# A two-layer graph network on one core: the list of non-loop edges built by a dense pack and a pick, its histogram taken over 98 tiles, the weight products formed behind layer one

## The chip, the core and the metric

The program runs on one core of a Trainium2 chip. The metric is the device time of that core in microseconds (us), the median of a few executions. Its engines are TensorE (PE, with the weight loads PEld beside it), VectorE (DVE), ScalarE (ACT), GpSimd (POOL) and SyncE (SP). Each has its own instruction queue, and they meet at semaphores.

## The reference

```
x: 50000 x 128 float32;  src, dst: 62500 indices, sorted by dst
# 6250 random pairs in both directions, and one self-loop for each node
deg_out, deg_in = counts of src, dst
layer(h, W, b) = relu(segment_sum((h * rsqrt(deg_out))[src], dst) * rsqrt(deg_in) @ W + b)
x1  = layernorm(x + layer(layer(x, W1, b1), W2, b2))
e   = relu([x1[src], x1[dst]] @ We1 + be1) @ We2 + be2
agg = segment_sum(e, dst)
x2  = x1 + relu([x1, agg] @ Wn1 + bn1) @ Wn2 + bn2
out = layernorm(x1 + x2)
```

50,000 of the 62,500 edges are the self-loops, which the kernel handles as dense work; 12,500 are non-loop edges whose rows must be gathered.

## The kernel before

Nodes are cut into G = 98 groups of 512, and each group into two halves of 256 (HN), which gives T = 196 node tiles. Three phases (`for s in range(3)`) go over the 98 groups: s = 0 and s = 1 are the two layers, s = 2 the edge and node networks. Between two phases every engine waits in `tables_complete` until the table that the phase before wrote (hs_tab, x_tab) is in memory.

For each node tile the phases need its non-loop edges, up to SLOTS = 128, packed into 128 slots. Such an edge is one number, a key: source index plus 65,536 times the place of its destination in the tile. Building these lists, the degrees and some small tables is the preamble, the subject of the change:

1. Check (`_`, the block of each engine). ScalarE's queue writes two DRAM tables of overlapping 484-wide windows of src and dst (`win_tab`, lines 1471 and 1472). VectorE counts where each group begins; GpSimd fetches for each group and half the window that holds its edges (line 1392); VectorE marks non-loop edges that belong to the half and forms keys (lines 1438 to 1449). A sum on TensorE and `regular_i` (line 1459) choose between the fast path and a general one.
2. Keys (`fast_vector`, lines 838 and 842). 16 rounds of MAX8 and MATCH_REPLACE8 on a 484-wide row for each half pull out 128 keys, 8 at a time. TensorE turns them; VectorE unpacks indices (`sidx`, `didx`, `dcode`, `srow`, `scol`) and signals `slots_set`, which lets GpSimd start the gathers of s = 0 (line 825, 196 of them, into the tile `early`).
3. Degrees. `places(h)` and `degrees_in(h)` (lines 883 and 1208) give the in-degrees. The out-degrees are a histogram: for each of the 196 node tiles VectorE writes two one-hot tiles (`hots`, lines 878 and 879, four buffers) and TensorE adds their product into the tile pA (`hist`, line 1203).
4. Tail. VectorE: out-degree and its reciprocal, the counts split in two, in-degree and its reciprocal, their transposes, bias parts, root parts (lines 899 to 931), and then, with TensorE, the weight products (`we2T`, `wes`, `wf`, `vrow`, `vparts`, lines 934 to 945), which only s = 2 reads. SyncE's queue stores root parts (line 714), loads `bdiag` (line 720), and loads the row codes of the first groups (`kT`, line 755), after which s = 0 starts on TensorE (lines 1282 and 1265).

`step(ins)` issues a VectorE instruction and waits for its end before the next.

Of the kernel before, what the change touches and what calls it, by code (L numbers as in the profile page):

```python
# [6 lines left out]
BF16 = mybir.dt.bfloat16  # L7
# [5 lines left out]
P = 128  # L13
# [3 lines left out]
def gnn(nc, x, src, dst, W1, b1, W2, b2, We1, be1, We2, be2, Wn1, bn1, Wn2, bn2, out):  # L17
# [5 lines left out]
    B = 4  # L23
# [7 lines left out]
    with ExitStack() as ctx:  # L31
# [46 lines left out]
        deg_in = sb("deg_in", [P, G * B])  # L78
# [103 lines left out]
        WIN = HN + SLOTS  # L182
        CS = 100
        CW = WIN + CS
        CL = (E - CW) // CS + 1
        KEY = 1 << 16

        win_tab = [nc.dram_tensor(f"win_tab{k}", [CL + 1, CW], I32, kind="Internal").ap() for k in range(2)]
# [13 lines left out]
        below = sb("below", [EP, 5, 2, G], BF16)  # L202
        onesb = sb("onesb", [P, P], BF16)
        first_win = sb("first_win", [P, 2])
        first_i = sb("first_i", [P, 2], I32)
        my_first = sb("my_first", [P, 2])

# [5 lines left out]
        win_i = [halved(within(2 * CW, I32)) for k in range(2)]  # L213
        win_f = [halved(within(2 * CW)) for k in range(2)]
        wa, wb = halved(within(2 * CW)), halved(within(2 * CW))
# [15 lines left out]
        late = sb("late", [P, 7, GN])  # L231
        hp = late[:, :, :].rearrange("p k n -> p (k n)")[:, 0:G * 32].bitcast(BF16).rearrange("p (g q) -> p g q", g=G)
# [45 lines left out]
        ranked = own("ranked"); rank_off = own("rank_off"); win_built = own("win_built"); below_set = own("below_set")  # L278
        counted = own("counted"); first_set = own("first_set"); win_in = own("win_in"); checked = own("checked"); check_sum = own("check_sum")
# [7 lines left out]
        class Phase:  # L287
            def __init__(self, s):
# [20 lines left out]
                self.scaled = own(f"scaled_{s}")  # L309
# [4 lines left out]
                self.rsum = own(f"rsum_{s}")  # L314
                self.radd = own(f"radd_{s}")
                self.hid = own(f"hid_{s}")
                self.hidact = own(f"hidact_{s}")
                self.outp = own(f"outp_{s}")
                self.posted = own(f"posted_{s}")
                self.rooted = own(f"rooted_{s}")  # L320
                self.recip = own(f"recip_{s}")
                self.inverted = own(f"inverted_{s}")
# [374 lines left out]
        def fast_sync(sp):  # L697
            sp.wait_ge(rows_set, 1)
            sp.dma_start(srow_tab, srows16[0:G, :, :].rearrange("g h n -> g (h n)")).then_inc(rows_saved, 16)
            for s in range(3):  # L700
# [3 lines left out]
                if s == 0:  # L704
# [5 lines left out]
                    sp.wait_ge(root_parts, 3)  # L710
# [11 lines left out]
                if s == 1:  # L722

                    sp.wait_ge(f_deg16, 4)
# [69 lines left out]
        def fast_pool(pool):  # L794

            for r in range(4):
                nc.gpsimd.memset(fr[r][:, :, :], 0.0).then_inc(f_clean, 1)
                nc.gpsimd.memset(fn[r][:, :], 0.0).then_inc(f_clean, 1)
            nc.gpsimd.memset(early_flat[:, 12 * CW:], 0.0).then_inc(f_clean, 1)
# [7 lines left out]
            pool.wait_ge(f_clean, 9)  # L807
# [21 lines left out]
        def fast_vector(dve, n):  # L829
# [6 lines left out]
            for k in range(SLOTS // 8):  # L836
                for h in range(2):
                    last = nc.vector.max(keys[0:G, h, 8 * k:8 * k + 8], wa[0:G, h, :])
                step(last)
                if k < SLOTS // 8 - 1:  # L840
                    for h in range(2):
                        last = nc.vector.match_replace(wa[0:G, h, :], keys[0:G, h, 8 * k:8 * k + 8], wa[0:G, h, :], -1.0)
                    step(last)
            dve.sem_inc(keys_set, 1)
# [6 lines left out]
            SHR, SHL, AND = ALU.logical_shift_right, ALU.logical_shift_left, ALU.bitwise_and  # L851

# [21 lines left out]
            def hots(t, k):  # L874

                wait(dve, f_hist, t - 3)
                of = bass.ds(t, 1)
                nc.vector.tensor_scalar(hot[k % 2][:, k // 2, :], iota_b[:, 0:P], srow[:, :, :].rearrange("p h g -> p (h g)")[:, of], None, ALU.is_equal)
                nc.vector.tensor_scalar(hotc[k % 2][:, k // 2, :], iota_c[:, :], scol[:, :, :].rearrange("p h g -> p (h g)")[:, of], None, ALU.is_equal).then_inc(f_hot, 1)
# [7 lines left out]
            dve.wait_ge(f_clean, 9)  # L887
# [18 lines left out]
            dve.wait_ge(f_in, 2)  # L906
            step(nc.vector.tensor_scalar(deg_in[:, :], pD[0][:, 0:G * B], 1.0, None, ALU.add))
            nc.vector.reciprocal(ndst[:, :], deg_in[:, :]).then_inc(f_recip, 1)
            dve.wait_ge(f_degt, 1)
            for c in range(4):  # L910
                m = min(P, G * B - c * P)
                nc.vector.tensor_copy(degT16[0:m, c, :], pB[0][0:m, c * P:(c + 1) * P]).then_inc(f_deg16, 1)

            dve.wait_ge(f_norm, 2)
            nc.vector.tensor_tensor(nboth[:, :], nsrc[:, :], ndst[:, :], ALU.mult).then_inc(both_set, 1)
# [7 lines left out]
            dve.wait_ge(root_set, 4)  # L923
            for rows, cols in ((P, slice(0, 3)), (G * B - 3 * P, slice(3, 4))):
                part = [rparts[k][0:rows, cols, :] for k in range(3)]
                rest = rootT[0:rows, cols, :]
                step(nc.vector.tensor_copy(part[0], rest))
                step(nc.vector.tensor_tensor(rest, rest, part[0], ALU.subtract))
                step(nc.vector.tensor_copy(part[1], rest))
                step(nc.vector.tensor_tensor(rest, rest, part[1], ALU.subtract))  # L930
                step(nc.vector.tensor_copy(part[2], rest))
            dve.sem_inc(root_parts, 3)
            dve.wait_ge(f_fuse_pe, 1)
            nc.vector.tensor_copy(we2T[:, :], pB[1][:, 0:D])
            nc.vector.tensor_tensor(wes[:, :], we1a[:, :], we1b[:, :], ALU.add).then_inc(f_fuse, 1)
            dve.wait_ge(f_fuse_pe, 2)
            nc.vector.tensor_copy(wf[:, :], pB[1][:, 128:128 + D])
            step(nc.vector.tensor_copy(vrow[:, :], pB[1][0:1, 256:256 + D]))

            for v, row in enumerate((vrow, be1r)):  # L940
                step(nc.vector.tensor_copy(vparts[:, 0 + v, :], row[:, :]))
                step(nc.vector.tensor_tensor(vres[:, 0, :], row[:, :], vparts[:, 0 + v, :], ALU.subtract))
                step(nc.vector.tensor_copy(vparts[:, 2 + v, :], vres[:, 0, :]))
                step(nc.vector.tensor_tensor(vres[:, 1, :], vres[:, 0, :], vparts[:, 2 + v, :], ALU.subtract))
                step(nc.vector.tensor_copy(vparts[:, 4 + v, :], vres[:, 1, :]))
            dve.sem_inc(f_parts, 1)
            dve.wait_ge(f_norm, 2)
# [149 lines left out]
        def fast_scalar(act):  # L1097
            act.wait_ge(f_recip, 1)
            nc.scalar.activation(nsrc[:, :], nsrc[:, :], ACT.Sqrt).then_inc(f_norm, 1)  # L1099
            act.wait_ge(f_recip, 2)  # L1100
            nc.scalar.activation(ndst[:, :], ndst[:, :], ACT.Sqrt).then_inc(f_norm, 1)
            act.wait_ge(f_norm, 2)
            act.wait_ge(f_degt, 1)
            act.wait_ge(f_deg16, 4)
            for c in range(4):
                m = min(P, G * B - c * P)
                nc.scalar.activation(rootT[0:m, c, :], pB[0][0:m, c * P:(c + 1) * P], ACT.Sqrt).then_inc(root_set, 1)
# [88 lines left out]
        def fast_tensor(pe):  # L1196
            pe.wait_ge(keys_set, 1)
# [13 lines left out]
            for k in range(4):  # L1211
                hist(k, k, start=k == 0)
            degrees_in(1)
            with pe.Fori(0, (T - 4) // 8 - 1) as i:
                for k in range(8):
                    hist(8 * i + (4 + k), k % 4)
            for k in range(8):
                hist(T - 8 + k, k % 4, stop=k == 7)
            pe.wait_ge(f_recip, 2)
            for c in range(4):  # L1220
                m = min(P, G * B - c * P)
                last = nc.tensor.transpose(pB[0][0:m, c * P:(c + 1) * P], deg_in[:, c * P:c * P + m], ident[:, :])
            last.then_inc(f_degt, 1)
            pe.wait_ge(loaded, 16 * LOADS)
# [9 lines left out]
            for s in range(3):  # L1234
                ph = phases[s]
                if s:
                    tables_complete(pe, s - 1)
# [283 lines left out]
```

## Time and profile before

| | |
|---|---|
| median of 3 runs | 1524.48 us (1524.09 to 1526.42) |
| profiled execution, its own time | 1521.91 us |
| its span | 1520.2 us |
| granted TensorE clock, mean | 0.969 |

The profile is of one execution. Its span starts at the first instruction and ends at the last; 1.7 us of the execution's own time lie around it. Idle time of an engine counts only where something on the path to the end waits for it.

### The profile page before, as it was taken

How to read it: one execution, taken by the hardware profiler on the slowest of the kernel's cores; microseconds unless marked ns; L12 is line 12 of the kernel's file. 1: busy time of each engine (PE TensorE's matmuls, PEld its weight loads, DVE VectorE, ACT ScalarE, POOL GpSimd, SP SyncE). 2: the span in 40 equal slices, each digit the busy share in tenths (PEclk: the TensorE clock that was granted, in tenths of full speed). 3: DMA queues.
4: the chain of work that ended last, by engine and by line, in shares of the span. 5: the costliest groups of instructions: out<-in, count | busy, mean ns of one | idle time of the engine just before them, and what ended most of it. 6: DMA issues, size and time to landing. Idle time of an engine off the chain costs nothing.

```text
span 1520.2 us, 37498 instructions
## 1 busy us (share of the span) xinstructions
PE 1273.0 (84%) x7865; PEld 940.0 (62%) x7865; DVE 1232.8 (81%) x4705; ACT 954.1 (63%) x2653; POOL 868.3 (57%) x825
## 2 busy tenths in 40 slices
PE   0028838999999967877878849999999999999997
PEld 0022206777888756666666637777777777777774
DVE  4989977888888849999999947877777777777776
ACT  0000005777777758777777737777777777777776
POOL 1557777774000037777677557766666666666660
PEclk9999869999999999999999979999999999999998
DMA  4001125676656658888888823333333333333332
GB/s 117 0 8 26 26 49 164 214 214 204 188 190 186 196 172 253 266 263 264 263 265 264 256 81 95 108 106 106 111 110 105 104 106 104 106 106 105 111 107 72
DMA packets 156302, 220.01 MB, mean 145 GB/s; under 512 B 45380, under 2 KB 61688, under 8 KB 156256
## 3 DMA queue, kind: packets, MB, share of 16 engines
q1 hardware_dynamic: 129608, 190.52, 39.6%
q0 software_dynamic: 25344, 26.61, 7.3%
q10 hardware_dynamic: 1304, 2.41, 0.5%
q14 instruction: 35, 0.29, 0.1%
q8 instruction: 11, 0.18, 0.1%
HBM read 166.97 MB, written 80.45 MB: 163 GB/s over the span
## 4 chain that ended last, share of the span: by engine, by line
PE 65%; DVE 18%; issue 6%; ACT 4%; DMA 4%; SPq 1%; DVEq 1%; ACTq 1%; POOL 0%; POOLq 0%
PE pA L1251 8%; PE pD L1331 6%; PE pB L1298 6%; PE pC L1337 6%; PE pC L1339 6%; PE pB L1293 5%; PE pA L1265 4%; PE pC L1251 4%; PE pB L1303 3%; PE pB L1304 3%; PE pA L1273 3%; PE pA L1274 3%; DVE fst L1023 3%; PE pA L1203 2%; DVE fhot L1006 2%
## 5 line engine op out<-in xcount | busy, mean ns | idle before, releaser
L825 POOL DMA_INDIRECT early<-in_x_dram,sidx x196 | 213.3, 1088 | 85.0 <-issue 71.0
L825 POOL DMA_INDIRECT ga<-hs_tab,sidx x100 | 116.0, 1160 | 234.7 <-DMA hs_tab<-go 188.2
L1293 PEld LDWEIGHTS pB<-w,aT 128*128 128x128 f32 x1568 | 206.1, 192 | 23.3
L1293 PE MATMUL pB<-w,aT 128*128 128x128 f32 x1568 | 206.7, 275 | 0.0
L1131 ACT COPY aT<-pA 128x512 f32<-128x512 f32 x196 | 114.8, 586 | 89.3 <-PE pA L1251 84.1
L825 POOL DMA_INDIRECT ga<-x_tab,sidx x100 | 101.2, 1012 | 92.6 <-issue 70.1
L1083 DVE TENSOR_TENSOR aT<-pC,early 128x512 f32<-128x512 f32 x98 | 67.8, 692 | 88.2 <-PE pC L1251 88.2
L825 POOL DMA_INDIRECT late<-hs_tab,sidx x96 | 109.1, 1136 | 41.2 <-issue 41.2
L825 POOL DMA_INDIRECT late<-x_tab,sidx x96 | 96.9, 1009 | 62.4 <-issue 62.1
L1119 ACT ACTIVATE go<-early,fnm,frs 128x128 f32<-128x128 f32 x300 | 125.8, 487 | 1.9 <-DVE fnm L999 1.9
L825 POOL DMA_INDIRECT ga<-x_tab,didx x100 | 104.9, 1049 | 30.5 <-issue 30.2
L1119 ACT ACTIVATE late<-early,fnm,frs 128x128 f32<-128x128 f32 x288 | 120.9, 487 | 0.8 <-DVE fnm L999 0.7
L825 POOL DMA_INDIRECT late<-x_tab,didx x96 | 98.3, 1024 | 29.3 <-issue 29.3
L1192 ACT ACTIVATE mT<-pC,bn1c 128x512 f32<-128x512 f32 x98 | 67.3, 687 | 69.6 <-PE pC L1341 69.6
L1157 ACT ACTIVATE z<-pB,ndst 128x128 f32<-128x128 f32 x392 | 109.9, 361 | 1.4 <-PE pB L1293 1.4
L1331 PE MATMUL pD<-wn,mT 128*128 128x128 f32 x784 | 103.7, 276 | 0.8 <-ACT mT L1192 0.8
L1298 PE MATMUL pB<-xT,wes 128*128 128x512 f32 x196 | 101.4, 600 | 1.2 <-ACT early L1135 1.2
L1099 ACT ACTIVATE nsrc<-nsrc 128x392 f32<-128x392 f32 x1 | 0.5, 529 | 159.3 <-DVE nsrc L900 159.3
L1337 PE MATMUL pC<-xT,wn1a 128*128 128x512 f32 x196 | 100.4, 594 | 0.0
L1339 PE MATMUL pC<-aT,wf 128*128 128x512 f32 x196 | 100.1, 592 | 0.0
L1331 PEld LDWEIGHTS pD<-wn,mT 128*128 128x128 f32 x784 | 95.3, 192 | 2.6 <-ACT mT L1192 1.5
L986 DVE BATCH_NORM_STATS2 fst<-early 128x6 f32<-128x128 f32 x392 | 85.5, 281 | 3.3
(224 smaller groups left out, 3615.1 us busy)
## 6 DMA issues: line engine op xcount, KB each, us to landing
early<-in_x_dram SPq DMA_DIRECT2D x97, 256.0 KB
hs_tab<-go SPq DMA_DIRECT2D x50, 256.0 KB
gx<-hs_tab SPq DMA_DIRECT2D x50, 256.0 KB
x_tab<-go SPq DMA_DIRECT2D x50, 256.0 KB, 3.1
gx<-x_tab SPq DMA_DIRECT2D x50, 256.0 KB
gx<-in_x_dram SPq DMA_DIRECT2D x49, 256.0 KB
out_dram<-go SPq DMA_DIRECT2D x49, 256.0 KB, 2.5
late<-in_x_dram SPq DMA_DIRECT2D x48, 256.0 KB
```

The costliest lines, as they stand in the source:

```text
L825: nc.gpsimd.indirect_dma_start(out=dest, out_offset=None, in_=(x, hs_tab, x1_tab)[s][:, :], in_offset=bass.IndirectOffsetOnAxis(ap=index, ...
L986: last = nc.vector.bn_stats(fst[g.r][:, i, :], fy[g.r][:, i, :])
L1083: nc.vector.tensor_tensor(aT[g.b][:, :], pC[0][:, :], fs[g.b][:, :], ALU.add).then_inc(ph.radd, 1)
L1119: last = nc.scalar.activation(fo[g.r][:, i, :], fy[g.r][:, i, :], ACT.Identity, scale=frs[g.r][:, i:i + 1], bias=fnm[g.r][:, i:i + 1])
L1131: nc.scalar.copy(aT[g.b][:, :], pA[g.b][:, :]).then_inc(ph.evacuated, 1)
L1157: last = nc.scalar.activation((fo[g.r] if s == 0 else z[g.b])[:, i, :], pB[g.b][:, i * D:(i + 1) * D], ACT.Relu, scale=(nboth if s == 0 el ...
L1251: last = nc.tensor.matmul(halves(dest, h), rows[:, h, :], ones_of[:, h, :].rearrange("p (i q) -> p i q", i=B), start=first and h == 0, sto ...
L1293: last = nc.tensor.matmul(pB[g.b][:, i * P:(i + 1) * P], aT[g.b][:, i * P:(i + 1) * P], (w1 if s == 0 else w2)[:, :], start=False, stop=i ...
L1298: nc.tensor.matmul(pB[0][:, :], wes[:, :], xT[g.b][:, :], start=True, stop=True)
L1331: last = nc.tensor.matmul(pD[g.b][:, i * P:(i + 1) * P], mT[g.b][:, i * P:(i + 1) * P], wn2[:, :], start=True, stop=True)
L1337: nc.tensor.matmul(pC[1][:, :], wn1a[:, :], xT[g.b][:, :], start=True, stop=False)
L1339: nc.tensor.matmul(pC[1][:, :], wf[:, :], aT[g.b][:, :], start=False, stop=False)
```

## The change

- Check. The window tables and their fetches go. VectorE works on 125 rows of 500 edges as loaded: the end of each node tile that closes with its last node's self-loop is found by arithmetic, spread over 197 columns and summed over rows by TensorE, which gives for each of the 196 tiles where its non-loop edges start and how many they are.
- Keys. Each row is two halves of 250 edges. 10 rounds pull out up to CAP = 80 non-loop edges of each half. Their rows are shifted to their place within 128 (seven conditional shifts, one for each bit), and TensorE joins them into 98 dense tiles of 128 edges (`dense`). For each node tile TensorE picks the two dense tiles that hold its edges, and seven more conditional shifts bring its first edge to slot 0.
- Histogram. It goes over the 98 dense tiles (`hrow`, `hcol`) and no longer over 196 node tiles, written out without a loop, 24 of them ahead of the second `degrees_in`.
- Tail. The in-degree and its reciprocal come first and do not wait for the histogram; transposes and root parts are single 512-wide instructions; `nboth` comes behind the root parts.
- Weight products. They are in a function `fuse`, called by VectorE and TensorE after s = 0 (TensorE waits for the result of group 97 first). TensorE waits for them at s = 1 and no longer at s = 0.
- GpSimd clears `early` whole (25,088 columns, before 19,280) and some tiles ahead of the check.

```diff
-            for k in range(SLOTS // 8):
+            for k in range(CAP // 8):
                 for h in range(2):
-                    last = nc.vector.max(keys[0:G, h, 8 * k:8 * k + 8], wa[0:G, h, :])
+                    last = nc.vector.max(ck[:, h, 8 * k:8 * k + 8], key[:, h, :])
                 step(last)
-                if k < SLOTS // 8 - 1:
+                if k < CAP // 8 - 1:
                     for h in range(2):
-                        last = nc.vector.match_replace(wa[0:G, h, :], keys[0:G, h, 8 * k:8 * k + 8], wa[0:G, h, :], -1.0)
+                        last = nc.vector.match_replace(key[:, h, :], ck[:, h, 8 * k:8 * k + 8], key[:, h, :], -1.0)
                     step(last)
...
+            width = CAP
+            for b, shift in enumerate(SHIFTS):
+                width += shift
+                a, moved = run[b % 2], run[(b + 1) % 2]
+                for h in range(2):
+                    last = nc.vector.tensor_scalar(kept[:, h, 0:width], a[:, h, PAD:PAD + width], nbit[0:EP, h, b:b + 1], None, ALU.mult)
+                step(last)
+                for h in range(2):
+                    last = nc.vector.scalar_tensor_tensor(moved[:, h, PAD:PAD + width], a[:, h, PAD - shift:PAD - shift + width], bit[0:EP, h, b:b + 1],
+                                                          kept[:, h, 0:width], ALU.mult, ALU.add)
+                step(last)
+            dve.sem_inc(rows_placed, 1)
...
+            dve.wait_ge(tiles_picked, 1)
+            width = HN
+            source = pB[0][0:G, :].rearrange("p (h n) -> p h n", h=2)
+            for b in range(6, -1, -1):
+                shift = SHIFTS[b]
+                width = SLOTS + shift - 1
...
-            for k in range(4):
-                hots(k, k)
+            for t in range(24):
+                hots(t, t % 4)
             dve.wait_ge(f_in, 1)
             places(1)
-            with dve.Fori(0, (T - 4) // 8) as i:
-                for k in range(8):
-                    hots(8 * i + (4 + k), k % 4)
-
-            dve.wait_ge(loaded, 16 * LOADS)
-            dve.wait_ge(f_hist, T)
+            for t in range(24, NC):
+                hots(t, t % 4)
+
+            dve.wait_ge(f_in, 2)
+            step(nc.vector.tensor_scalar(deg_in, pD[0][:, 0:G * B], 1.0, None, ALU.add))
+            nc.vector.reciprocal(ndst[:, :], deg_in).then_inc(f_recip, 1)
+            dve.wait_ge(f_hist, NC)
...
-            act.wait_ge(f_deg16, 4)
-            for c in range(4):
-                m = min(P, G * B - c * P)
-                nc.scalar.activation(rootT[0:m, c, :], pB[0][0:m, c * P:(c + 1) * P], ACT.Sqrt).then_inc(root_set, 1)
+            act.wait_ge(f_deg16, 1)
+            nc.scalar.activation(rootT, pB[0][:, :].rearrange("p (c q) -> p c q", c=4), ACT.Sqrt).then_inc(root_set, 1)
...
+            def fuse():
+                pe.wait_ge(loaded, 16 * LOADS)
+                pe.wait_ge(phases[0].result, G)
+                nc.tensor.transpose(pB[1][:, 0:D], we2[:, :], ident[:, :]).then_inc(f_fuse_pe, 1)
+                pe.wait_ge(f_fuse, 1)
+                nc.tensor.matmul(pB[1][:, 128:128 + D], we2T[:, :], wn1b[:, :], start=True, stop=True)
+                nc.tensor.matmul(pB[1][0:1, 256:256 + D], be2c[:, :], wn1b[:, :], start=True, stop=True).then_inc(f_fuse_pe, 1)
...
+                if s == 1:
+                    fuse()
                 if s:
                     tables_complete(pe, s - 1)
+                if s == 1:
+                    pe.wait_ge(f_parts, 1)
...
-            pool.wait_ge(first_set, 1)
-            pool.wait_ge(win_built, 64)
-            for k in range(2):
-                for h in range(2):
-                    nc.gpsimd.indirect_dma_start(out=win_i[k][0:G, h, :], out_offset=None, in_=win_tab[k][:, :],
-                                                 in_offset=bass.IndirectOffsetOnAxis(ap=first_i[0:G, h:h + 1], axis=0)).then_inc(win_in, 16)
+            for b, shift in enumerate(SHIFTS):
+                nc.gpsimd.memset(powers[:, b:b + 1], shift).then_inc(consts, 1)
```

On VectorE, between the branch into the fast path and the turned keys, the kernel before has nothing but rounds on 484-wide rows (the first and the last of them):

```order
L838 MAX keys<-early 98x8 x2
L842 MATCH_REPLACE early<-keys,early 98x484 x2
...
L842 MATCH_REPLACE early<-keys,early 98x484 x2
L838 MAX keys<-early 98x8 x2
L846 CAST kT<-pA 128x196
```

After the change the same place holds, behind ten rounds, the unpacking, the shifts and the pick (in these rows xT holds the edge keys, late the shifted rows, mT integer scratch and pB the picked tiles):

```order
L883 MAX xT<-xT 125x8 x2
L887 MATCH_REPLACE xT<-xT 125x250 x2
...
L906 SCALAR_TENSOR_TENSOR late<-xT 125x2x80
L912 TENSOR_SCALAR late<-late,nbit 125x81 x2
L915 SCALAR_TENSOR_TENSOR late<-late,bit 125x81 x2
...
L930 COPY ga<-pC 98x128
L932 TENSOR_SCALAR ga<-pC 128x98
...
L948 TENSOR_SCALAR late<-pB,nbit 98x191 x2
L951 SCALAR_TENSOR_TENSOR late<-pB,bit,late 98x191 x2
```

So six rounds are gone and every row of a round is 234 columns narrower, and 28 pairs of shift instructions and some thirty small instructions stand behind them.

On TensorE, from the turned keys to the first product of s = 0, the kernel before has the in-degree products, 196 histogram products and the weight products:

```order
L1199 MATMUL pA<-ident,keys 128x98 x2
L1208 MATMUL pD<-hi,late 64x4 x98
L1203 MATMUL pA<-hotc,hot 128x392 x4
L1208 MATMUL pD<-hi,late 64x4 x98
...
L1203 MATMUL pA<-hotc,hot 128x392 x8
L1222 MATMUL pB<-ident,deg_in 128x128 x3
L1222 MATMUL pB<-ident,deg_in 8x128
L1225 MATMUL pB<-ident,we 128x128
L1227 MATMUL pB<-wn1b,we2T 128x128
L1228 MATMUL pB<-wn1b,be2c 1x128
```

and the changed one has:

```order
L1321 MATMUL pA<-ident,keys 128x98 x2
L1330 MATMUL pD<-hi,late 64x4 x98
L1325 MATMUL pA<-hotc,hot 128x392 x24
L1330 MATMUL pD<-hi,late 64x4 x98
L1325 MATMUL pA<-hotc,hot 128x392 x74
L1340 MATMUL pB<-ident,deg_in 128x128 x4
L1405 MATMUL pC<-hotc,hot 128x392
```

The histogram is 24 + 74 products in place of 196, and the three products on the weights have left the place.

## Rows read from the trace of the kernel before

**Rows 1.** The page's 40 slices: TensorE's busy tenths and its granted clock in tenths.
```profile
PE   0028838999999967877878849999999999999997
PEclk9999869999999999999999979999999999999998
```

**Rows 2.** Windows: length, then busy PE, PEld, DVE, ACT, POOL (instructions), PEclk, DMA share, GB/s.
```profile
43.36:84.41 41.05, 0.00 (x0) 0.00 (x0) 40.01 (x92) 1.13 (x1) 21.75 (x20) 1.00 0.00 0
90.91:200.51 109.60, 84.74 (x392) 30.13 (x392) 100.44 (x397) 0.00 (x0) 87.05 (x75) 0.89 0.10 23
200.51:236.79 36.28, 7.70 (x26) 3.24 (x26) 23.59 (x65) 2.90 (x10) 27.73 (x29) 0.53 0.35 86
236.79:548.63 311.84, 307.31 (x2042) 247.23 (x2042) 260.15 (x866) 234.51 (x780) 98.26 (x94) 1.00 0.62 193
```

**Rows 3.** Timeline of the check, 0 to 44 us: start, length, engine, line, instruction.
```profile
9.73 0.42 DVE L1416 CAST code<-src_i 125x500 f32<-125x500 int32 x1 [2.74 <-DMA dst_i<-in_dst_dram]
23.36 1.17 POOL L1392 DMA_INDIRECT early<-win_tab,first_i  x1 [19.90 <-DMA win_tab<-in_dst_dram]
30.57 1.24 DVE L1438 CAST early<-early 98x968 f32<-98x968 int32 x2 [14.05 <-DMA early<-win_tab,first_i]
32.93 0.85 DVE L1442 TENSOR_SCALAR early<-early,my_first 98x484 f32<-98x484 f32 x2
33.81 1.17 DVE L1444 SCALAR_TENSOR_TENSOR early<-early 98x968 f32<-98x968 f32 x1
35.01 1.17 DVE L1445 SCALAR_TENSOR_TENSOR early<-early 98x968 f32<-98x968 f32 x1
40.50 0.16 DVE L1450 TENSOR_TENSOR check<-check 98x1 f32<-98x1 f32 x1
40.88 0.16 DVE L1452 SCALAR_TENSOR_TENSOR check<-check,off 98x1 f32<-98x1 f32 x1
43.36 1.23 DVE L838 MAX8 keys<-early 98x8 f32<-98x484 f32 x2 [1.06 <-issue]
```

**Rows 4.** Timeline, the second round's MAX8, and GpSimd's clear beside it.
```profile
45.24 16.16 POOL L799 MEMSET early<- 128x19280 f32 x1
...
46.02 1.23 DVE L838 MAX8 keys<-early 98x8 f32<-98x484 f32 x2
```

**Rows 5.** Timeline of the histogram on VectorE, and one of its waits.
```profile
117.36 0.50 DVE L878 TENSOR_SCALAR hot<-iota_b,srow 128x128 bf16<-128x128 bf16 x1 [4.81 <-PE pA L1203]
199.67 0.31 DVE L879 TENSOR_SCALAR hotc<-iota_c,scol 128x392 bf16<-128x392 f16 x1
200.51 0.57 DVE L899 TENSOR_SCALAR deg_out<-pA 128x392 f32<-128x392 f32 x1 [0.52 <-PE pA L1203]
```

**Rows 6.** Timeline of the tail, from the transposes to the row codes.
```profile
210.10 0.87 DVE L912 CAST degT<-pB 128x128 bf16<-128x128 f32 x4 [1.21 <-PE pB L1222]
217.01 0.21 DVE L927 CAST code<-code 8x128 bf16<-8x128 f32 x1
218.43 5.96 SPq L714 DMA_DIRECT2D root_tab<-code  x12
218.49 0.29 DVE L934 COPY we2T<-pB 128x128 f32<-128x128 f32 x1
223.39 0.21 DVE L945 CAST vparts<-vres 1x128 bf16<-1x128 f32 x1
230.38 0.29 DVE L1054 TENSOR_SCALAR hot<-kT,iota_p 128x256 bf16<-128x256 bf16 x1 [6.78 <-DMA kT<-srow_tab]
```

**Rows 7.** One line's instructions (L825): the gathers of s = 0, nanoseconds min/median/max, first and last start.
```profile
L825 POOL DMA_INDIRECT early<-in_x_dram,sidx x196: 992/999/7172, 90.7 to 362.0; - x196
```

**Rows 8.** Timeline between s = 0 and s = 1.
```profile
546.38 2.25 ACT L1157 ACTIVATE go<-pB,deg_out 128x128 f32<-128x128 f32 x8 [0.52 <-PE pB L1293]
552.50 0.25 SPq L730 DMA_DIRECT2D vpart_tab<-vparts  x1
556.12 1.09 PE L1265 MATMUL pA<-ident,gx 128*128 128x128 f32 x4 [8.67 <-DMA ga<-hs_tab,sidx]
```

More of the change, by code:

```diff
@@ L181, in gnn @@
         T = 2 * G
[L182 to L185, printed above, removed]
         KEY = 1 << 16
-        win_tab = [nc.dram_tensor(f"win_tab{k}", [CL + 1, CW], I32, kind="Internal").ap() for k in range(2)]
+        EH = ET // 2
+        CAP = 80
+        EN = E - N
+        NC = -(-EN // P)
+        PAD = P // 2
+        WIDE = PAD + P + CAP
+        SHIFTS = [1 << b for b in range(7)]
+        assert NC == G and EH < HN and T * HN >= N > (T - 1) * HN and N % HN
         vpart_tab = nc.dram_tensor("vpart_tab", [6, D], BF16, kind="Internal").ap()
@@ L794, in fast_pool @@
         def fast_pool(pool):
[L796 to L799, printed above, removed]
+            nc.gpsimd.memset(early_flat, 0.0).then_inc(f_clean, 1)
             for t in fd:
@@ new lines, in fast_vector @@
+            width = HN
[3 more added lines that the diff above has]
+                width = SLOTS + shift - 1
+                moved = slid[b % 2]
+                for h in range(2):
+                    last = nc.vector.tensor_scalar(stay[:, h, 0:width], source[:, h, 0:width], nbit[0:G, h, b:b + 1], None, ALU.mult)
+                step(last)
+                for h in range(2):
+                    last = nc.vector.scalar_tensor_tensor(moved[:, h, 0:width], source[:, h, shift:shift + width], bit[0:G, h, b:b + 1],
+                                                          stay[:, h, 0:width], ALU.mult, ALU.add)
+                step(last)
+                source = moved
@@ L844, in fast_vector @@
+            for h in range(2):
+                last = nc.vector.scalar_tensor_tensor(keys[0:G, h, :], iota_c[0:G, 0:SLOTS], sg[0:G, 2 + h:3 + h], source[:, h, 0:SLOTS], ALU.is_lt, ALU.mult)
+            step(last)
+            step(nc.vector.tensor_scalar(keys[0:G, :, :], keys[0:G, :, :], -1.0, None, ALU.add))
             dve.sem_inc(keys_set, 1)
@@ L922, in fast_vector @@
             dve.sem_inc(bias_parts, 1)
[L923 to L945, printed above, removed]
@@ L1433, in _ @@
-            step(nc.vector.tensor_tensor_reduce(out=edge_f[0][:, :], in0=rank[:, :], in1=loop[:, :], scale=1.0, scalar=0.0,
-                                                op0=ALU.mult, op1=ALU.add, accum_out=check[0:EP, 0:1]))
-            dve.wait_ge(win_in, 64)
-            for k in range(2):
-                last = nc.vector.tensor_copy(win_f[k][0:G, :, :], win_i[k][0:G, :, :])
-            step(last)
-            nc.vector.tensor_tensor(wa[0:G, :, :], win_f[0][0:G, :, :], win_f[1][0:G, :, :], ALU.not_equal)
@@ L1452, in _ @@
-            step(nc.vector.scalar_tensor_tensor(check[0:G, 1:2], check[0:G, 5:6], float(SLOTS), off1[0:G, :], ALU.is_gt, ALU.add))
+            nc.vector.scalar_tensor_tensor(ends, end_i, float(HN - 1), loop[:, :], ALU.is_equal, ALU.mult)
+            step(nc.vector.scalar_tensor_tensor(packed, edge_f[1][:, :], 63.0, edge_at, ALU.mult, ALU.add))
+            for h in range(2):
+                half = slice(h * EH, (h + 1) * EH)
+                last = nc.vector.scalar_tensor_tensor(key[:, h, :], ends[:, half], 1.0, packed[:, half], ALU.mult, ALU.mult, accum_out=endv[0:EP, h:h + 1])
```

282 lines of the change are left out of this document (192 added, 90 removed).

## The prediction

> **What bounds the kernel now.** I read the page's slices first. TensorE is busy to nine tenths or more from the seventh or eighth slice on, apart from a stretch in the middle, and hardly at all before the fourth [rows 1]: the preamble is the part in which TensorE does not set the pace. The windows give its stages. In the 41.05 us of the keys VectorE is busy for 40.01 and TensorE for nothing; in the 109.60 us of the degrees VectorE is busy for 100.44; from 200.51 to 236.79, the tail, nothing is busy for long; then s = 0 runs for 311.84 us with TensorE busy for 307.31 [rows 2]. So up to 200 us the path is VectorE's queue, then a chain through SyncE's stores and loads, and every microsecond taken from it moves all three phases forward whole. The timeline gives what VectorE waits for in the check: the edge lists until 9.73 us, then 14.05 us for the window fetches, which GpSimd itself issued only after 19.90 us of waiting for the window tables [rows 3].
>
> **How instructions are priced.** Two linked VectorE instructions of a few columns start 0.19 us apart (40.50 to 40.88 is two of them). Linked ones of 968 columns with two operands start 1.20 us apart (33.81 to 35.01), so a column costs 1.04 ns over the 0.19. The pair of 484-column multiplications by a scalar takes 0.88 us with its link (32.93 to 33.81), which is 0.37 for the pair and 0.53 ns a column [rows 3]. These three prices carry the new code.
>
> **The check: -20.0, and -2.5 for its start.** Before, it lasts from 9.73 to 41.04 (40.88 + 0.16), 31.3 us; its last 2.3 us, to the first MAX8 at 43.36, stay [rows 3]. Changed, VectorE has ten instructions of 500 columns (0.19 + 0.52 = 0.71 each, 7.1), five of some 197 columns (0.39, 1.95) and about twelve narrow links (2.3): 11.3 us. TensorE's two sums lie beside the narrow ones. That is 20.0 less. The start is another matter: the edge lists arrived while ScalarE's queue was writing the window tables. With those gone they may land earlier; nothing shows by how much. One end is no gain. For the other, the nearest row is a transfer in the gap between phases, where TensorE starts 3.6 us after VectorE's table has been sent on (552.50 to 556.12) [rows 8]; lists asked for at about 1 us would then be there at about 5, a gain of 4.9. GpSimd's longer list of constants, 3 us more than before by its sizes, keeps it from that end. I take the middle, 2.5.
>
> **The keys: +3.7.** A round starts 2.66 us after the one before (43.36, 46.02) [rows 3, 4] and makes four passes of 484 columns. With 250 columns it makes four passes that are 234 shorter: 4 x 234 x 1.04 ns = 0.97, so 1.69 us. Nine of them and a last MAX8 pair (0.77) are 16.0 us. The seven shifts forward have widths that sum to 807, the seven back 1,016. Each is a multiplication pair and a two-operand pair: 28 x 0.37 + 1,823 x (1.06 + 2.08) ns = 10.4 + 5.7 = 16.1 us. The rest is three instructions of 500 columns (2.1), about twenty of 80 to 256 (0.33, 6.6), sixteen narrow links (3.0) and one trip to TensorE and back (1.0): 12.7. TensorE's packing products lie behind VectorE's work on the starts, the picking products behind the work on `hcol`. The sum is 44.8 us against 41.05 [rows 2]: what the narrower rounds save, the shifts take, and 3.7 more. The bounds: if MAX8 and MATCH_REPLACE8 cost as much at 250 columns as at 484, ten rounds are 25.2 us, +9.2; if they cost in proportion, 13.0, -3.0. The trace has one width only; I take the line by columns, because every other instruction lies on it. GpSimd's clear of `early` grows from 16.16 us [rows 4] by 25,088 / 19,280 to 21.0, and ends near 41 us, some 30 us ahead of `slots_set`; it would count only beyond that.
>
> The Trainium skill (VectorE: DVE Perf Modes, The TRN2 errata) says that a VectorE instruction on SBUF pays a fixed extra per instruction, and advises tiles of 512 elements or more. It speaks against this change, which puts some ninety narrow instructions where thirty wide pairs stood. The fixed part here is the 0.15 to 0.19 us of rows 3, and the trace agrees with it in kind; by the page's formula of 58 cycles at 0.96 GHz, some 0.06 us each, an estimate, the keys would come out about 10 us lower than my sum.
>
> **The histogram: -43.1.** From 117.36 to 199.98 VectorE writes the one-hot pairs of 188 tiles without a wait of note, 0.44 us a tile; TensorE waits for each [rows 5]. 98 tiles fewer are 43.1 us. Writing the loop out changes no instruction of a tile, and moving 24 tiles ahead of the second `degrees_in` moves the 4.81 us wait for TensorE [rows 5], but does not remove it, because there are four buffers either way.
>
> **The tail: -3.3.** In-degree and reciprocal come while the last product runs, so the 0.52 us wait for it goes [rows 5], and so does the 1.21 us wait for the transposes [rows 6]. The product `nboth` (392 columns, 0.19 + 0.41 = 0.6) goes behind the root parts. The separate split of the last eight rows (217.01 to 218.43, 1.42) goes; five wide instructions grow by 128 columns (0.47): 0.95. Together 3.3. ScalarE's single square root hides behind the bias parts. SyncE's chain from `root_parts` at 218.43 to the row codes at 230.38, 12 us [rows 6], stays.
>
> **The weight products: 0 there, +0.5 later.** On VectorE they take 5.1 us (218.49 to 223.60), but begin when SyncE has already been released (218.43) and end 6.8 us ahead of the next thing VectorE can do (230.38) [rows 6]. Removing them gives nothing. After s = 0 they begin with its last result at 548.63 (546.38 + 2.25), add a transpose (0.5) and 5.1 us, and end at about 554.3. SyncE wants them for `vpart_tab`, which it issued at 552.50, and its loads for s = 1 stand behind that: 1.8 us late. TensorE began at 556.12 on a gather, not on those loads [rows 8], and the next groups are paced by gathers too. Ends 0 and +2; I take 0.5.
>
> **Sum.** -2.5 - 20.0 + 3.7 - 43.1 - 3.3 + 0.5 = -64.7 us. The profiled execution's own 1521.9 becomes 1457.2; the median is 2.6 higher, so 1459.8. Phase s = 0 starts at about 171.5 instead of 236.79. Its gathers start at 90.7 - 18.8 = 71.9, and their last lands, 275 us on, near 347 [rows 7]; group 97 wants it near 477. The lead shrinks but stays.
>
> **The rivals.**
>
> *Dear narrow code* (keys at their upper bound, +9.2): 1469. For it: the one width in the trace. Against it: the line through all other instructions.
>
> *A lower TensorE clock in the in-degree products.* The granted clock averages 0.89 in the degrees window and 0.53 in the tail [rows 2]; it fell after TensorE had been working in the histogram. Now 24 histogram tiles come before the second set of in-degree products, which VectorE waits for (4.81 us). At 1.2 GHz that wait about doubles: +5, 1465; with both sets +10. Against it: the clock read 1.00 all through the 41 us in which TensorE did nothing [rows 2].
>
> The Trainium skill (TensorE: Matmul & The Clock Gate, Part 1) has an idle array fall to the lower level and start there; this trace's record of 1.00 in an idle stretch disagrees, but if the page were right both sets would already be priced at that level in rows 5, and this rival would give nothing.
>
> *The gathers decide* (slower than before). They are 1.39 us apart (271.3 / 195) [rows 7]. If they meet s = 0's transfers and stretch, s = 0 follows them once they pass (477 - 72) / 196 = 2.07 us apart; slower than before it gets from 2.4 on, and 2.5 gives about 1545. Against it: in the old run half of them ran beside s = 0, with no wait of TensorE to be seen (307.31 of 311.84 busy).
>
> *The general path is taken*, if a half row has over 80 non-loop edges or a tile over 128. The reference's inputs give at most 67 and 89. Its three passes over 500 edge tiles would cost at least two transfers of some 3 us each: over 9 ms more.
>
> **Chances.** Forecast, with its terms within their bounds, 0.73; narrow code dear 0.10; clock 0.08; better than 1449, through prices too high throughout, 0.06; gathers or general path 0.02; all that is left, about no change, 0.01. The likeliest case alone spans 1451 to 1468. The range takes in the two dear cases and most of the cheap one: 1449 to 1475. Faster by over 0.2% (3 us, what a measurement of this kernel can tell) 0.97, within 0.2% 0.01, slower 0.02.
>
> **What would show it.** The changed profile should have: the first MAX8 near 21 us; the rounds 1.7 us apart; the turned keys 45 us after the first MAX8; 98 histogram tiles at 0.44 us; root parts near 153 and s = 0's first products near 171; s = 0 itself 312 us long; s = 1's first product within 2 us of its old distance from s = 0's last result. It would be wrong if rounds stay near 2.6 us, if TensorE is waited for in the histogram, if s = 0 shows waits for `early`, or if the gap ahead of s = 1 grows by more than 2 us.

## The result, and the profile after

The changed kernel takes 1477.78 us (median of 4 runs, 1476.94 to 1478.48), against 1525.45 us for the kernel before, measured beside it (4 runs, 1524.09 to 1527.1). The ratio is 0.9693, with a 95% interval of 0.9676 to 0.9711. It is faster by 3.1%, where 4.2% was forecast, and it lies 2.8 us above the range (1449 to 1475). The profiled execution went from 1521.91 to 1477.16, that is -44.8 us where the sum said -64.7. Some 20 us of the forecast gain are missing. In the experiments below one run of the last kernel is left out of its median: 1480.9 us, at a mean granted clock of 0.926 where the other five had 0.961 to 0.967.

The page after, its span and the same slices as in [rows 1]:

```profile
span 1475.4 us, 36460 instructions
...
PE   1036389999999787877877499999999999999997
PEclk9997699999999899999999889999999999999999
```

TensorE is at work by the fourth slice now, but there is still a nearly empty stretch ahead of it. The windows after, with the columns of [rows 2]: the first two are the keys, cut at 41.26; then, behind 6.5 us of unpacking indices that are not shown, come the degrees (to the end of the last one-hot pair), the tail, s = 0, and the gap to s = 1.

```profile
20.33:41.26 20.93, 1.47 (x8) 1.38 (x8) 20.93 (x1) 1.11 (x1) 20.93 (x2) 1.00 0.00 0
41.26:86.65 45.39, 3.94 (x17) 3.39 (x17) 42.09 (x156) 0.00 (x0) 4.02 (x11) 1.00 0.00 0
93.16:159.20 66.04, 45.69 (x293) 20.22 (x293) 57.28 (x201) 0.00 (x0) 53.55 (x42) 0.84 0.09 22
159.20:192.21 33.01, 5.91 (x23) 2.48 (x22) 18.89 (x44) 2.76 (x7) 25.39 (x26) 0.59 0.37 96
192.21:504.18 311.97, 307.56 (x2042) 245.88 (x2042) 261.28 (x866) 234.53 (x780) 136.97 (x130) 1.00 0.69 196
504.18:513.05 8.87, 1.10 (x5) 0.55 (x6) 4.85 (x18) 0.00 (x0) 4.70 (x5) 0.62 0.42 128
```

The first window is the odd one. VectorE is busy for all of its 20.93 us, with one instruction. The timeline after shows which one, and what GpSimd does beside it:

```profile
7.47 0.42 DVE L1540 CAST code<-src_i 125x500 f32<-125x500 int32 x1 [7.47 <-DMA dst_i<-in_dst_dram]
...
20.23 21.01 POOL L827 MEMSET early<- 128x25088 f32 x1 [14.07 <-DVE regular_i L1583]
20.33 20.93 DVE L872 TENSOR_SCALAR row_base<-code 125x2 f32<-125x2 f32 x1 [1.05 <-issue]
41.29 0.45 DVE L873 TENSOR_SCALAR base<-row_base 125x2 f32<-125x2 f32 x1
41.78 1.17 DVE L875 TENSOR_SCALAR xT<-code,base 125x250 f32<-125x250 f32 x2
42.99 0.68 DVE L878 TENSOR_TENSOR xT<-xT,code 125x500 f32<-125x500 f32 x1
44.41 0.74 DVE L883 MAX8 xT<-xT 125x8 f32<-125x250 f32 x2
46.09 0.74 DVE L883 MAX8 xT<-xT 125x8 f32<-125x250 f32 x2
...
87.39 0.36 DVE L961 CAST kT<-pA 128x196 int32<-128x196 f32 x1 [0.74 <-PE pA L1321]
```

`row_base` has two columns and takes 20.93 us; the next instruction of the same size takes 0.45. It ends at 41.26 (20.33 + 20.93), GpSimd's clear of `early` at 41.24 (20.23 + 21.01). Nothing names a wait: the time is entered as busy time of VectorE. In the kernel before, the fast path began with MAX8 at 43.36, and the 16.16 us clear ran beside the rounds, which kept their pace of 2.66 us [rows 3, 4].

The rest after, from the timeline: places, the root parts' stores, the row codes, and the two rows that answer to those of `vpart_tab` and s = 1's start in [rows 8].

```profile
93.16 6.69 DVE L995 TENSOR_TENSOR late<-iota_b,dq 128x6272 bf16<-128x6272 bf16 x1
94.49 6.23 POOL L853 DMA_INDIRECT early<-in_x_dram,sidx  x1 [0.30 <-issue]
...
173.88 5.91 SPq L745 DMA_DIRECT2D root_tab<-code  x12
185.74 0.35 DVE L1161 TENSOR_SCALAR hot<-kT,iota_p 128x256 bf16<-128x256 bf16 x1 [11.42 <-DMA kT<-srow_tab]
...
509.64 0.24 SPq L761 DMA_DIRECT2D vpart_tab<-vparts  x1
513.05 1.09 PE L1388 MATMUL pA<-ident,gx 128*128 128x128 f32 x4 [7.05 <-DMA gx<-hs_tab]
```

VectorE's 33.01 us tail ends on the same chain through SyncE as before. The gap ahead of s = 1 is now ended by a load from SyncE's queue (`gx`), where it was a gather before.

### The profile page after: what moved, and what is told of

It is laid out like the page before. It is cut to its first block, busy times and chain, and to the rows that moved or that the text cites. A ratio compares the mean times of both kernels' runs of the same rounds, so it can differ in the third digit from the quotient of the medians.

```text
span 1475.4 us, 36460 instructions
## 1 busy us (share of the span) xinstructions
PE 1240.7 (84%) x7786; PEld 934.6 (63%) x7786; DVE 1202.7 (82%) x4569; ACT 954.2 (65%) x2650; POOL 874.4 (59%) x825
## 3 DMA queue, kind: packets, MB, share of 16 engines
q0 software_dynamic: 25088, 25.85, 7.3%
## 4 chain that ended last, share of the span: by engine, by line
PE 67%; DVE 20%; issue 5%; ACT 4%; DMA 2%; SPq 1%; DVEq 0%; ACTq 0%; POOL 0%; POOLq 0%
PE pA L1374 8%; PE pD L1454 6%; PE pB L1421 6%; PE pC L1460 6%; PE pC L1462 6%; PE pB L1416 5%; PE pA L1388 5%; PE pC L1374 4%; PE pB L1427 3%; PE pB L1426 3%; DVE fst L1130 3%; PE pA L1396 3%; PE pA L1397 3%; DVE early L1122 2%; DVE fhot L1113 2%
```

## The experiments

The first question was what holds `row_base`. One theory: GpSimd's memset and an instruction of VectorE with one tensor operand (a copy, a cast, or a `tensor_scalar`, whose other operand is a number or one value for each partition) exclude each other, and each waits until the other's instruction is over, whatever its size. Rival: something of VectorE's own at the entry of the new code (a slow first instruction after the branch) which happens to be as long.

**The clear moved beside the rounds.** GpSimd waits until VectorE is through its five first instructions.

```diff
+            pool.wait_ge(started, 1)
             nc.gpsimd.memset(early_flat, 0.0).then_inc(f_clean, 1)
...
             step(nc.vector.scalar_tensor_tensor(flat_key, loop[:, :], 0.0, flat_key, ALU.is_equal, ALU.mult))
+            dve.sem_inc(started, 1)
 
             for k in range(CAP // 8):
```

> The changed kernel, except that GpSimd waits with its clear of early until VectorE has done the five steps ahead of the rounds. Collision theory (a VectorE instruction in a two-port mode stands still while a GpSimd memset runs; MAX8 and MATCH_REPLACE8 do not): row_base takes 0.15 us, the rounds keep their 1.68 us beside the memset, the first small copy behind them stands for about 5 us until the memset of 21 us ends, and the small memsets behind it cost another 1 to 2; s = 0 starts some 14 to 15 us earlier than at 192.2, the execution takes about 1462.5. Rival (the first instruction behind the branch waits for its code to be loaded): row_base takes 21 us again and the time stays at 1477 or more.

Measured: 1465.39 us (one run; before 1526.57 beside it). The timeline:

```profile
20.59 0.17 DVE L874 TENSOR_SCALAR row_base<-code 125x2 f32<-125x2 f32 x1 [1.05 <-issue]
23.15 21.01 POOL L829 MEMSET early<- 128x25088 f32 x1 [17.00 <-DVEq L882]
24.87 0.74 DVE L886 MAX8 xT<-xT 125x8 f32<-125x250 f32 x2
26.55 0.74 DVE L886 MAX8 xT<-xT 125x8 f32<-125x250 f32 x2
...
39.09 5.10 DVE L893 CAST place_i<-place 125x2 int32<-125x2 f32 x1
```

`row_base` takes 0.17 us. The rounds run beside the same 21.01 us clear at their 1.68 us, and the first copying instruction after them, a cast of two columns, now stands 5.10 us until the clear ends (44.16 and 44.19). So the stall moves with the clear, and the slow-entry rival falls. s = 0 begins at 177.7 instead of 192.21, 14.5 us earlier, as expected; the one run's time is 3 us above the expected 1462.5.

**The clear in pieces of 512 columns**, at the old place:

```diff
-            nc.gpsimd.memset(early_flat, 0.0).then_inc(f_clean, 1)
+            for c in range(49):
+                nc.gpsimd.memset(early_flat[:, 512 * c:512 * (c + 1)], 0.0).then_inc(f_clean, 1)
```

> The changed kernel with the clear of early as 49 memsets of 512 columns and not one. If the port is held for one instruction, VectorE's waiting instruction gets in behind a piece (0.5 us): each of the five steps ahead of the rounds waits up to one piece, 1 to 3 us in all, the rest as in the run beside the rounds, and the execution takes 1459 to 1462. If the port is not given up between back-to-back memsets, row_base stands for 21 us again: 1477. Code loading: 1477 as well.

Measured: 1463.46 us (one run). The timeline:

```profile
20.50 0.43 DVE L873 TENSOR_SCALAR row_base<-code 125x2 f32<-125x2 f32 x1 [1.06 <-issue]
21.46 1.17 DVE L876 TENSOR_SCALAR xT<-code,base 125x250 f32<-125x250 f32 x2
22.67 0.68 DVE L879 TENSOR_TENSOR xT<-xT,code 125x500 f32<-125x500 f32 x1
```

The clear is as large and lies beside the same instructions, but no step beside the pieces is held for longer than about one of them each time: `row_base` is at 0.43 us instead of 0.17, and the pair on 250 columns at 1.17 instead of 0.61 with GpSimd idle. The instruction with two tensor operands takes 0.68 us in both cases. So it is not the sum of GpSimd's work that sets the stall but the length of its instruction at hand. The short waits add up: s = 0 begins at 175.3, 3.3 us later than with no clear on GpSimd (172.0, below), and the time is 1.5 us above what was expected.

**The same stall put into the kernel before.** Two probes put one two-column instruction ahead of the rounds: the first with one tensor operand, the second with two. The third puts both among the rounds, as the diff shows. Their results are used by nothing.

```diff
                 step(last)
+                if k == 1:
+                    step(nc.vector.tensor_tensor(fc[0][:, :], tile_first[:, 0, 0:2], tile_first[:, 1, 0:2], ALU.add))
+                if k == 3:
+                    step(nc.vector.tensor_scalar(fc[0][:, :], tile_first[:, 0, 0:2], 1.0, None, ALU.add))
```

> The kernel before with one more VectorE instruction ahead of the rounds: a tensor_scalar on two columns (its result is not used). Collision theory: the probe starts as GpSimd's ten small memsets and the clear of 16.16 us run, and stands until these end, near 61.4 us; the rounds start 17 to 18 us later, and the execution takes about 1540. Code loading, or any other cause tied to the changed program: the probe costs 0.2 us, 1522 to 1527.

> The same probe as a tensor_tensor with two operands in SBUF on two columns. If any instruction that reads through the second port collides, it stands like the other one: 1540. If only the doubled read of one operand does, it costs 0.2 us: 1522 to 1527. In the changed kernel's trace two-operand instructions of full length ran beside GpSimd's small memsets, so I lean to the second.

> The kernel before with two probes that do land beside its long clear of early (16.16 us): a two-column tensor_tensor behind the second MAX8 pair and a two-column tensor_scalar behind the fourth; the results are not used. The earlier probes met a memset of 0.5 us only. If VectorE's doubled read stands until the GpSimd memset at hand has ended, the tensor_tensor costs 0.2 us and the tensor_scalar stands from about 52.5 to 61.4 us, some 9 us; the execution takes about 1533. If only the changed program has the stall, 1522 to 1527.

Measured: 1524.64 and 1523.73 us (one run each; before 1526.57 beside them), and 1533.98 us for the third (one run; before 1521.87, median of 11). The first expectation missed: the stall was to bring about 1540. The probe met a short memset that stands ahead of the long one, as its timeline shows:

```profile
44.16 0.52 POOL L797 MEMSET ga<- 128x512 f32 x1 [15.00 <-DVE regular_i L1460]
44.27 0.44 DVE L836 TENSOR_SCALAR fc<-tile_first 128x2 f32<-128x2 f32 x1 [1.06 <-issue]
```

It stood until that instruction ended (44.68 and 44.71) and was through before the long one began at 46.14. That is what the pieces showed, but here it left the theory without its large case. The second probe met the same short memset, and with two tensor operands it was not held:

```profile
42.88 0.52 POOL L797 MEMSET ga<- 128x512 f32 x1 [14.95 <-DVE regular_i L1460]
42.98 0.16 DVE L836 TENSOR_TENSOR fc<-tile_first 128x2 f32<-128x2 f32 x1 [1.06 <-issue]
```

The third probe gives the large case, in the timeline:

```profile
45.29 16.16 POOL L799 MEMSET early<- 128x19280 f32 x1
47.33 0.16 DVE L841 TENSOR_TENSOR fc<-tile_first 128x2 f32<-128x2 f32 x1
52.84 8.64 DVE L843 TENSOR_SCALAR fc<-tile_first 128x2 f32<-128x2 f32 x1
```

In the middle of one clear, the instruction with two tensor operands takes 0.16 us, and the one with a single tensor operand stands 8.64 us, to within 0.03 us of the clear's end (61.45 and 61.48). s = 0 begins 8.8 us later than in the kernel before (245.6 against 236.79); the single run's time is 12.1 us longer, and where the other 3 us arise is not shown. So the stall is bound to neither the new code nor the longer clear. The kernel before was free of it because only MAX8 and MATCH_REPLACE8 ran beside the clear.

**The clear on ScalarE.** The engine is idle there.

```diff
-            nc.gpsimd.memset(early_flat, 0.0).then_inc(f_clean, 1)
...
+            for c in range(7):
+                nc.scalar.activation(early_flat[:, 3584 * c:3584 * (c + 1)],
+                    ones[:, 0:1].to_broadcast([P, 3584]), ACT.Identity, scale=0.0).then_inc(f_clean, 1)
```

> The changed kernel with early cleared by ScalarE, idle there, in seven activations of 3,584 columns. VectorE meets only GpSimd's small memsets (4 us from 20.2 us on): each of its first instructions waits up to 0.6 us, 1 to 2 us in all. s = 0's first product at 172 to 173 us and not at 192.2; the execution 19 to 20 us below the changed kernel, 1457 to 1459. If ScalarE's writes held VectorE up as well, row_base would stand again: 1477.

Measured: 1458.83 us (median of 4 runs, 1457.37 to 1459.94), ratio to before 0.9584 (0.9570 to 0.9598). The timeline:

```profile
20.39 0.43 DVE L871 TENSOR_SCALAR row_base<-code 125x2 f32<-125x2 f32 x1 [1.06 <-issue]
21.50 21.66 ACT L1205 ACTIVATE early<-ones 128x3584 f32<-128x3584 f32 x7
```

Twenty-one microseconds of clearing on ScalarE hold nothing of VectorE's. s = 0 begins at 172.0, where the forecast had 171.5, against 192.21 in the changed kernel. The profiled execution takes 1458.31 us where the changed kernel's took 1477.16. So the 20 us that were missing lie ahead of s = 0 and come back there (20.2); 18.9 of them are left at the end of the execution.

**The weight products back ahead of s = 0**, with the clear on ScalarE, is that last kernel with one part of the change undone, on VectorE as shown and likewise on TensorE:

```diff
             for s in range(3):
                 ph = phases[s]
-                if s == 1:
+                if s == 0:
                     fuse()
```

> As the run before it (ScalarE clears), and the weight products back ahead of s = 0. My step: in the tail they lie inside VectorE's wait of 11.4 us for the row codes, so s = 0 starts at the same time, and the gap ahead of s = 1 is 7.5 us and not 8.9: 0 to 1.5 us faster than the run before it. Rival (their move is worth their 5 us): s = 0 starts up to 5 us later, and the time is 3 to 5 us longer.

Measured: 1458.80 us (1457.49 to 1459.69), ratio 0.9581 (0.9567 to 0.9595): the same as the kernel above. s = 0 begins at 171.8, against 172.0. Its gap ahead of s = 1 is 7.6 us, and a gather ends it, as in the kernel before:

```profile
488.74 0.36 SPq L779 DMA_DIRECT2D gx<-hs_tab  x1
492.15 1.09 PE L1387 MATMUL pA<-ident,gx 128*128 128x128 f32 x4 [8.82 <-DMA ga<-hs_tab,sidx]
```

With the products behind s = 0 (the kernel above) the gap is 8.7 us, about 1 us longer, and s = 1 is 2 us shorter (336.2 against 338.2), so that s = 2 begins within 1 us in both. Their place is worth nothing measurable.

**The histogram over 196 node tiles**, written out in the new way, with the clear on ScalarE: the change without its fewer tiles.

```diff
-                nc.vector.tensor_scalar(hotc[k % 2][:, k // 2, :], iota_c[:, :], hcol[:, t:t + 1], None, ALU.is_equal).then_inc(f_hot, 1)
+                nc.vector.tensor_scalar(hotc[k % 2][:, k // 2, :], iota_c[:, :], scol[:, :, :].rearrange("p h g -> p (h g)")[:, t:t + 1], None, ALU.is_equal).then_inc(f_hot, 1)
...
-            for t in range(24, NC):
+            for t in range(24, T):
```

> The changed kernel with early cleared by ScalarE, and the histogram back over the 196 node tiles (written out, srow and scol in place of hrow and hcol). The prediction's step: VectorE sets 0.44 us for each tile, so 98 more cost 43.1 us, s = 0 starts at about 215 and not at 172, and the execution takes about 1501. If code without a loop or the place of the second in-degree products had a part in the gain, the cost is not 43: above 46 or below 40.

Measured: 1504.43 us (1504.33 to 1504.53; before 1523.12), ratio 0.988 (0.9852 to 0.9909). s = 0 begins at 215.2, 43.2 us later than with 98 tiles (172.0). The second halves of the one-hot pairs, in this kernel (count, nanoseconds min/median/max, first and last start):

```profile
L990 DVE TENSOR_SCALAR hotc<-iota_c,scol x196: 306/312/485, 80.2 to 181.7; 128x392 bf16<-128x392 f16 x196
```

and in the changed kernel:

```profile
L991 DVE TENSOR_SCALAR hotc<-iota_c,hcol x98: 307/311/476, 100.5 to 158.9; 128x392 bf16<-128x392 f16 x98
```

One instruction costs the same in both (312 and 311 ns). The dense tiles save by their number alone. The whole execution is 45.6 us longer than with 98 tiles, where 43 were expected; 2.4 us of that arise behind s = 0's start and are not explained.

**All together:** ScalarE clears `early`, GpSimd's other memsets wait until VectorE's five first instructions are done, and SyncE stores `vpart_tab` at the end of its list for s = 1.

```diff
+            pool.wait_ge(started, 1)
...
-                    sp.wait_ge(f_parts, 1)
-                    sp.dma_start(vpart_tab.rearrange("(o k) d -> o k d", o=1), vparts[:, :, :]).then_inc(f_parts_in, 16)
...
                 pipeline(sp, body, 3 if s == 0 else 0, lag, 2)
+                if s == 1:
+                    sp.wait_ge(f_parts, 1)
+                    sp.dma_start(vpart_tab.rearrange("(o k) d -> o k d", o=1), vparts[:, :, :]).then_inc(f_parts_in, 16)
```

> ScalarE clears early, GpSimd's other memsets wait for the rounds, and SyncE stores the vparts behind the stores of s = 1, so that its first loads of s = 1 do not wait for the weight products. First MAX8 at 23.2 us as in the run beside the rounds, no stretched VectorE instruction behind, s = 0's first product near 171.3, the gap ahead of s = 1 at 7.5 us. The execution takes 1454 to 1457, 21 to 23 us below the changed kernel.

Measured: 1457.73 us (median of 5 runs, 1455.59 to 1460.77), just above the 1454 to 1457 that were expected; ratio 0.9577 (0.9565 to 0.9589). It beats both kernels, by 4.2%, and by about 1.2% as the two ratios to before have it (0.9577 and 0.9693); from the one with only the clear on ScalarE it can't be told apart. Its timeline and its windows for s = 0, the gap and s = 1:

```profile
20.35 0.17 DVE L873 TENSOR_SCALAR row_base<-code 125x2 f32<-125x2 f32 x1 [1.06 <-issue]
...
38.85 0.17 DVE L892 CAST place_i<-place 125x2 int32<-125x2 f32 x1
```

```profile
170.90:482.60 311.70, 307.73 (x2042) 245.73 (x2042) 260.95 (x865) 234.49 (x780) 139.95 (x130) 1.00 0.68 196
482.60:490.30 7.70, 1.11 (x6) 0.56 (x6) 4.84 (x18) 0.00 (x0) 3.90 (x4) 0.68 0.55 176
490.30:829.20 338.90, 259.40 (x1667) 220.16 (x1668) 297.78 (x1470) 252.80 (x784) 225.69 (x199) 0.97 0.81 250
```

No narrow instruction is stretched, s = 0 begins at 170.9, and the gap is down to 7.7 us. But s = 1 takes 338.9 us where the changed kernel's took 335.4. The 1.2 us won in the gap are not seen at the end of s = 1. It was the same with the weight products (gap 7.6, s = 1 338.2, against 8.7 and 336.2); why s = 1 takes longer behind a shorter gap is not shown.

## Why the prediction was wrong, point by point

**The step that failed** is in the keys: "GpSimd's clear of `early` grows from 16.16 us [rows 4] by 25,088 / 19,280 to 21.0, and ends near 41 us, some 30 us ahead of `slots_set`; it would count only beyond that." Its length (21.01) and its end (41.24) came out as stated. Wrong was that it would count only for the one who waits for its result. It also counts for an instruction of VectorE that stands beside it and needs nothing of it. The trace of before had the clear beside MAX8 and MATCH_REPLACE8 alone, which it doesn't hold; the new code put an instruction with one tensor operand beside it. That instruction took 20.93 us where it takes 0.17 alone, a cost of 20.8 us that had no term, no bound and no rival. It is all of the missing 19.9 us (64.7 - 44.8): without it the profiled gain would be 65.6, 0.9 more than the sum.

A sign of it stood in the rows of before: the gathers of s = 0 take 0.999 us each, but one took 7172 ns [rows 7]. Beside it ran a long instruction of VectorE, and the two ended within 0.9 us of each other:

```profile
103.69 6.69 DVE L883 TENSOR_TENSOR late<-iota_b,dq 128x6272 bf16<-128x6272 bf16 x1 [3.76 <-PE pD L1208]
104.07 7.17 POOL L825 DMA_INDIRECT early<-in_x_dram,sidx  x1 [0.30 <-issue]
```

The Trainium skill (Advanced Engine Details and Errata, GPSIMD Details) says that GpSimd shares a read and a write interface with VectorE, and names as conflicts VectorE's instructions in a two-port mode and those with two SBUF inputs. The runs agree on the first: 20.93 and 8.64 us on f32 `tensor_scalar` instructions and 5.10 on a cast from f32. The Trainium skill (VectorE: DVE Perf Modes, Mode 2×_2P) has `tensor_scalar` and `tensor_copy` as the instructions that can use both read ports for one tensor. On the second the runs show both answers: the f32 instruction with two tensor operands took 0.16 us in the midst of a 16.16 us memset, so a memset does not hold it; but the gather's issue above stood beside one with two bf16 operands. Read beside rows 4, the first conflict would have given the stall a place and a price.

**The start**: -2.26 (9.73 to 7.47) against -2.5. That the window tables' going is the reason was not tried by itself. The check with it took 23.0 us less up to the first instruction of the keys (43.36 to 20.33), against 22.5; the check alone is 20.8 less, against 20.0.

**The keys without the stall**: 45.39 us against 44.8. The rounds are 1.68 us apart against 1.69, so the line by columns held for MAX8 at a width that the trace of before did not have, and the rival of dear narrow code (+9.2) did not come. Nor did the prediction's other estimate for the keys, about 10 us less than the sum. One of the prediction's own marks was set wrong: the first MAX8 "near 21 us" left out the steps that the sum itself puts ahead of it. It starts at 44.41, and with the clear on ScalarE at 23.97.

**The histogram**: the degrees, up to the end of the last one-hot pair, went from 109.07 (90.91 to 199.98) to 66.04 us, -43.0 against -43.1; undone by itself it was 43.2.

**The tail**: from the end of the last one-hot pair to the root parts' stores 14.6 us instead of 18.4, -3.8 against -3.3. SyncE's chain from there to the row codes is 11.9 us (173.88 to 185.74) against 12.

**The weight products**: removing them gave nothing ahead of s = 0, as forecast. Behind it the gap grew by 1.4 us (7.49 to 8.87) for the reason given, `vpart_tab` late in SyncE's queue: 5.5 us behind s = 0's last result (504.18 to 509.64) instead of 3.9, and with that store moved away the gap was 7.7. Then s = 1 became 2.0 us shorter (337.4 to 335.4). From s = 0's last result to s = 2's first product it is 344.3 us against 344.9 before: -0.6, against +0.5.

**The clock rival** did not come, but the argument against it was wrong too. VectorE's two waits for TensorE in this stage are 4.35 and 4.34 us, where they were 3.76 and 4.81. And the second set of in-degree products, at a granted clock of 0.50, took as long as the first, where the profile shows 1.00 (windows after, with the columns of [rows 2]):

```profile
100.50:105.90 5.40, 5.39 (x99) 5.38 (x100) 1.53 (x8) 0.00 (x0) 4.18 (x5) 1.00 0.10 25
122.57:127.96 5.39, 5.39 (x99) 5.38 (x100) 1.52 (x8) 0.00 (x0) 4.17 (x5) 0.50 0.12 29
```

The 1.00 of the early stretches is no reading. The trace's record of the clock begins at 129.5 us in the kernel before and at 110.4 us in the changed one, and ahead of its first entry the column shows 1.00 for want of one. What TensorE's level was there can be read from instructions of one kind. These are histogram products of the kernel before, from 90 to 108 us, from 122 to 129, and from 130 to 133.2, behind the record's start (count, busy us, mean ns):

```profile
L1203 PE MATMUL pA<-hotc,hot 128*128 128x392 bf16 x4 | 1.5, 528 | 0.0
L1203 PE MATMUL pA<-hotc,hot 128*128 128x392 bf16 x17 | 7.4, 508 | 0.1
L1203 PE MATMUL pA<-hotc,hot 128*128 128x392 bf16 x8 | 2.8, 361 | 0.8 <-DVE hotc L879 0.6
```

The first two groups are as slow as those where the record says 0.50 (508 ns from 133.3 to 136 us); in the changed kernel the 11 histogram products up to 110 us, right behind the first set, take 518. So TensorE stood at its lower level (1.2 GHz) from its first histogram products on, both sets of in-degree products were priced at that level before the change as after it, and the rival had nothing to add. That is the other case that the prediction named for it. The reading "the clock read 1.00 all through the 41 us" [rows 2] does not hold as evidence, and the mean of 0.89 for the degrees is too high by the same gap in the record.

**The gathers**: those of s = 0 began at 92.98 (forecast 71.9, of which the stall is 20.8), and TensorE shows no wait for `early`; s = 0 took 311.97 us against 311.84.

## What to carry to other kernels

When code is changed beside a long instruction of GpSimd, ask of each of VectorE's new instructions which kind it is, not only who waits for GpSimd's result. Beside a memset of GpSimd, MAX8, MATCH_REPLACE8 and f32 instructions with two tensor operands ran on; casts and scalar operations stood until it was over. Beside GpSimd instructions that also read a tensor none of this was tried. An instruction that is many times as long as its neighbours of the same size may be such a stall, though a profile enters it as busy time: look at what GpSimd does beside it. Cut GpSimd's instruction into pieces where the two must overlap, or give the work to an idle ScalarE, which here held nothing up.

Before a granted clock of 1.00 early in a profile is used as evidence, compare the durations of one kind of TensorE instruction in that stretch and in another.

## What the runs showed of the hardware

The stall lasts as long as the one GpSimd instruction at hand: 20.93 us beside one memset of 21.01, 0.43 us beside memsets of 512 columns that sum to as much. It works the other way too: GpSimd's issue of one gather took 6.23 us beside VectorE's 6.69 us bf16 instruction with two tensor operands (94.49 and 93.16 in the rows after), where the median of such issues is 0.999 [rows 7]; both ended within 0.9 us of each other. The kernel before has the same with 7.17 us (above). Both were read from the traces and not tried by themselves.
